# A macaron block (feed-forward, differential attention, feed-forward): the projection's place among TensorE's work of an attention step

## What was changed

In TensorE's step of attention the projection (its wait for psM and its three passes) is issued before the four transposes. Each instruction keeps its waits, and the other engines' programs are the same. Of the 64 slots' steps, the even ones from 0 to 54 have a projection of q or k and the odd ones from 1 to 7 one of the values; transposes begin with step 4.

```diff
             for i in range(ATTN_STEPS):
                 if i + 1 < SLOTS:
                     score(i + 1)
-                for past in turned_at(i):
-                    transpose_p(past)
                 if i in M_AT:
                     pe.wait_ge(*read(M_ORDER[M_ORDER.index(M_AT[i]) - 1]))
                     fill_m(M_AT[i])
+                for past in turned_at(i):
+                    transpose_p(past)
                 for kt, lag in enumerate(WEIGH):
                     if (g := pair_due(i, lag)) is not None:
                         weigh_v(g, kt)
```

## The program it belongs to

```python
x = x + 0.5 * ffn(layernorm(x))          # 8 experts, all applied: silu(x@wg) * (x@wu) @ wd, summed
x = x + attn(layernorm(x))
x = x + 0.5 * ffn(layernorm(x))

# attn, 16 heads, each with two score maps of depth 64:
Q = einsum('bse,hec->bhsc', X, Wq) + bq   # c = 128: two halves of 64
K = einsum('bse,hec->bhsc', X, Wk) + bk
V = einsum('bse,hed->bhsd', X, Wv) + bv
P = softmax(Q1 @ K1.T / 8) - lam * softmax(Q2 @ K2.T / 8)
O = P @ V
attn = layernorm(concat_heads(O) @ Wo + bo) * gamma + beta, times 0.2
```

## Baseline

| | us |
|---|---|
| time, median of 3 (lowest, highest) | 343.24 (340.29, 352.66) |
| the profiled execution's time | 341.69 |
| its span (slowest core; others from 335.6) | 339.5 |
| TensorE busy | 320.4 (94%) |
| VectorE busy | 262.9 (77%) |
| ScalarE busy | 259.4 (76%) |
| GpSimd busy | 218.1 (64%) |
| chain that ended last | TensorE 76%, VectorE 12%, ScalarE 4%, DMA 4% |

### One profiled run, no edit

One profiled execution on the slowest core, in us unless ns is written; L12 is line 12 of the kernel. 1 busy time (PEld: TensorE's weight loads), 2 busy tenths in 40 slices (PEclk: granted clock), 3 DMA queues, 4 the chain that ended last, 5 costly groups with the idle time before them and its releaser, 6 DMA issues.

```text
span 339.5 us, 5207 instructions; the slowest of 8 cores (335.6 to 339.5 us)
## 1 busy us (share of the span) xinstructions
PE 320.4 (94%) x1652; PEld 215.6 (64%) x1652; DVE 262.9 (77%) x496; ACT 259.4 (76%) x566; POOL 218.1 (64%) x203
## 2 busy tenths in 40 slices
PE   7779999999979899999999999999898999999996
PEld 7557788886745554555455555455456888888884
DVE  4446788986789988899988899888895676666663
ACT  3628888885579898898989999899963287777762
POOL 2406567796159798799999888889971135544510
PEclk9997999999999999999999999999999999999999
DMA  6177657631000030000030000000000002433000
GB/s 169 50 192 137 180 134 174 162 106 51 2 0 2 2 93 2 1 0 2 0 96 1 0 2 0 2 2 0 2 0 4 0 0 65 123 93 93 3 0 31
DMA packets 21532, 16.73 MB, mean 49 GB/s; under 512 B 3289, under 2 KB 17410, under 8 KB 21506
## 3 DMA queue, kind: packets, MB, share of 16 engines
q1 hardware_dynamic: 21506, 16.41, 18.2%
HBM read 16.14 MB, written 0.26 MB: 48 GB/s over the span
## 4 chain that ended last, share of the span: by engine, by line
PE 76%; DVE 12%; ACT 4%; DMA 4%; issue 2%; SPq 1%; POOL 0%; DVEq 0%; ACTq 0%
PE psA L893 13%; PE psO L919 8%; PE psA L35 8%; PE psA L36 8%; PE psA L39 8%; PE psT L910 7%; PE psY L35 5%; PE psY L39 4%; PE psY L36 4%; DMA raw_d<-in_L_ffn_Wd_dram 4%; DVE neg_max L548 3%; PE psM L35 3%; DVE e L555 2%; PE psM L39 2%; PE psM L36 2%
## 5 line engine op out<-in xcount | busy, mean ns | idle before, releaser
L548 DVE TENSOR_REDUCE neg_max<-psA 128x1 f32<-128x512 f32 x128 | 81.9, 681 | 10.5 <-PE psA L893 10.0
L734 ACT ACTIVATE e<-psA,neg_max 128x512 f32<-128x512 f32 x128 | 87.2, 695 | 3.1 <-DVE neg_max L548 2.8
L510 DVE TENSOR_TENSOR e<-psA,e 128x512 f32<-128x512 f32 x64 | 44.1, 691 | 42.7 <-ACT e L693 37.6
L428 POOL TENSOR_TENSOR e<-e 128x512 f32<-128x512 f32 x48 | 63.2, 1316 | 5.6
L693 ACT ACTIVATE e<-psA 128x512 f32<-128x512 f32 x64 | 38.2, 598 | 23.2 <-PE psA L39 22.4
L422 POOL TENSOR_SCALAR e<-e,recips 128x512 f32<-128x512 f32 x48 | 42.2, 879 | 18.6 <-DVE recips L552 18.5
L741 ACT ACTIVATE room<-psT 128x512 f32<-128x512 f32 x60 | 36.6, 610 | 9.3 <-PE psT L910 9.0
L402 POOL TENSOR_TENSOR wd_lo<-raw_d,wd_hi 128x512 fp32r<-128x512 f32 x15 | 19.7, 1315 | 31.9 <-ACT wd_hi L678 31.9
L402 POOL TENSOR_TENSOR wg_lo<-raw_g,wg_hi 128x512 fp32r<-128x512 f32 x15 | 22.1, 1473 | 27.8 <-ACT wg_hi L678 27.8
L910 PE MATMUL psT<-ident,e 128*128 128x128 f32 x240 | 39.3, 286 | 0.1
L910 PEld LDWEIGHTS psT<-ident,e 128*128 128x128 f32 x240 | 25.2, 140 | 21.9 <-issue 20.1
(11 more groups left out here) (178 smaller groups left out, 725.5 us busy)
## 6 DMA issues: line engine op xcount, KB each, us to landing
raw_g<-in_L_ffn_Wg_dram SPq DMA_DIRECT2D x16, 256.0 KB, 2.9
raw_u<-in_L_ffn_Wu_dram SPq DMA_DIRECT2D x16, 256.0 KB, 3.3
raw_d<-in_L_ffn_Wd_dram SPq DMA_DIRECT2D x16, 256.0 KB, 3.7
room<-in_L_attn_Wq_dram SPq DMA_DIRECT2D x4, 256.0 KB, 6.7
room<-in_L_attn_Wk_dram SPq DMA_DIRECT2D x4, 256.0 KB, 6.1
room<-in_L_attn_Wv_dram SPq DMA_DIRECT2D x2, 256.0 KB, 5.1
room<-in_L_attn_Wo_dram SPq DMA_DIRECT2D x2, 256.0 KB, 4.3
x_a<-in_L_attn_X_dram SPq DMA_DIRECT2D x2, 128.0 KB, 2.6
```

The lines of the kernel that those rows point to most:

```text
L428: nc.gpsimd.tensor_tensor(e1[:, i % E1], e1[:, i % E1], e2[:, i % E2], ALU.add).then_inc(probs_pool, 1)
L510: nc.vector.tensor_tensor(hid[:, g % 2], psU[g % 2], gate[:, g % 2], ALU.mult).then_inc(hid_done, 1)
L548: nc.vector.tensor_reduce(neg_max[:, i % E1, n:n + 1], psA[i % 2][:, n], axis=AX_X, op=ALU.max, negate=True).then_inc(max_done, 1)
L734: nc.scalar.activation(e, psA[i % 2][:, n], ACT.Exp, bias=neg_max[:, i % E1, n:n + 1], accum_out=sums[:, i % E1, n:n + 1]).then_inc(exp_do ...
```

## Timing with the edit

The edit cost 3.0% of the run time.

The changed kernel took 352.32 us (median of 4, 349.96 to 354.15), the kernel before, now with one more time, 347.95 us (median of 4, 340.29 to 352.99). In some executions of a kernel the cores of one die show a lower granted clock (about 0.91 in most of them) and the time is some per cent longer, so the ratio, and every time told from here on, leaves such executions out (of the kernel before, 352.66 and 352.99 us). The ratio is 1.0305, 95% interval 1.016 to 1.045: the change is slower, and it is not settled whether by more than 2%.

The account below looks back on a forecast made before the run. The prediction took attention to be bound by an almost tight ring of TensorE and ScalarE. 21 x 0.62 + 5 x 0.1 = 13.5 us, about 14.5 us with later scores, feed-forward untouched, gave 357.5 us, range 348 to 363.

Parts of the forecast that it names:

- the early projection profits nobody: In attention, the projection's result is there early, but ScalarE takes it only after the copy; 0.62 us lost per pair.
- this ring: TensorE and ScalarE in attention, scores waiting for exponentials two steps earlier: 4.42 us, almost tight against a 4.68 us pair.
- the pair shown: Two attention steps of the kernel before, 4.68 us, whose last score was said to wait for ScalarE.
- The delay per plain pair: Score two steps later, in pairs with projection and transposes: at 5.30 us against 4.68, so 0.62 us per pair.
- 21 such pairs: Of 26 attention pairs with projection and transposes, the 21 without output projection, each charged 0.62 us.
- The scores starting later behind the transposes than behind the projection: Attention scores start 0.58 us behind transposes, where the projection started 0.41 us behind; makes the sum about 14.5 us.
- Five pairs with an output projection: Attention pairs where the output projection also runs and TensorE's own work takes over 5.3 us: 0.1 us each.
- The sum: Loss in attention: 21 x 0.62 + 5 x 0.1 = 13.5 us, about 14.5 us with the later scores.
- The prediction's rival, that the copies have slack: ScalarE's copies have slack in most pairs, VectorE gets projections sooner: 345 us; chance of within 2% 0.14.

Follow-up runs that it names:

- the rounding first: Changed kernel, plus ScalarE takes the projection before copying the transposed probabilities; first to last score 156.92 us, two times, 342.25 and 343.69 us.

## Afterwards

### Why the prediction was right in direction and too high in size

**The main cause, as measured.** In attention two instructions of ScalarE stand in a fixed order, the copy of the transposes first and the rounding of the projection second. With TensorE's order turned round, the copy waits for transposes that stand behind the projection, and all that hangs on ScalarE comes later. ScalarE's idle time ahead of the copies went from 9.3 to 23.7 us, and the attention stage from 154.58 to 164.30 us, first to last score. With ScalarE's two turned round as well, under the same new order of TensorE, the stage took 156.92 us. So 7.38 of the 9.72 us come from the engine behind TensorE taking the two results in the other order; 2.34 stay, 0.95 of them in a single step.

**Where it comes out.** Two thirds of the loss lie in the 15 steps with transposes whose neighbour in front has a projection too (4 to 16, 49 and 52; with the change in those alone the stage lost 6.55 us). There the projection first waits until VectorE has read the previous one out of the bank that all projections share, and now the transposes wait too. That makes a loop: the transposes, ScalarE's copy of them, ScalarE's rounding of the projection, VectorE's low part, and TensorE's three passes of the next projection. It takes 3.44 us where the step took 2.53. The wait without the passes does not suffice: with the wait alone ahead of the transposes and the passes behind, the stage lost 1.86 us. The rest is in the steps where projections are two steps apart: 4.96 us a pair of steps against 4.68, by the ring from a score over projection, transposes, ScalarE's copy, rounding and exponentials to the score two steps later. With the change in these alone the stage lost 4.15 us, 1.18 of it in a single step (21), in which TensorE waited for VectorE's low part of the attention output.

**Step by step.**

- That the change is slower, because the transposes' copy comes first on ScalarE and the early projection profits nobody: right, and shown by turning ScalarE's order.
- That this ring was almost tight before the change, with a score that waited for ScalarE in the pair shown: wrong. The row that said so was a weight load's. The score's matmul had no idle time in front, and the product with the values had just ended (207.04 + 1.01 = 208.05 us, and the same 1.01 us without idle time at every such product). TensorE's own work set the 4.68 us. The ring was an estimated 0.90 + 0.75 + 2.56 = 4.21 us (score to transposes and transposes to copy from the kernel before, copy to the score after next from the changed one), some 0.47 us shorter.
- The delay per plain pair (a step with a projection and one without, no output projection), 0.62 us: mis-sized, 0.28 us measured. The new ring, from a score to the score after next, is 4.96 us, not 5.30. The piece from the copy to the score after next is 2.56 us, not 2.77 (the 2.77 held 0.21 of TensorE's work), the passes take 0.80 us ahead of the transposes, not 0.88, and the transposes to the copy 0.70, not 0.75.
- 21 such pairs, from step 4 on, all of one kind: wrong. The values' projections reach to step 15 and not to step 7, so the first 13 steps with transposes (4 to 16) all hold a projection. The wait for the bank, which moved with the passes, had no term in the sum; the steps in which it counts carry the larger part of the loss, 6.55 us with the change in them alone.
- The scores starting later behind the transposes than behind the projection: right, but small. TensorE's own time for such a step went from 2.19 to 2.23 us.
- Five pairs with an output projection at little cost, 0.1 us each: right in the cost, 0.03 to 0.06 us a pair (5.40 to 5.43 us against 5.37), but there are four of them.

The forecast was 357.5 us (348 to 363) and the time 352.32. The sum was 14.5 us and the stage lost 9.72. That the time lay in the range is in part luck: the term for the plain pairs was twice too large, and the term for the wait was missing. The forecast of more than 2% slower is neither confirmed nor refuted by the ratio of 1.0305 (1.016 to 1.045). The prediction's rival, that the copies have slack, was in part real: of the 0.80 us by which the projection delays the copy, 0.05 came back in a shorter way from transposes to copy, 0.47 was slack, and 0.28 was lost.

### What to carry to other kernels

When an engine's order of two results is changed, look at the order in which the next engine takes them: a result that is early is worth nothing if the consumer's program asks for the other one first. Move the wait together with the work in mind: a wait that stands in front of independent work lengthens every loop that runs through that work, and steps in which a shared bank is refilled back to back show it first. And read who ended a wait at the row of the matmul, not at that of its weight load; in the kernel before, 34.2 us of idle time stood ahead of the scores' weight loads and 0.3 us ahead of their matmuls.

### What the runs showed of the hardware that was not expected

Step 21 of attention took 2.49 us before, 2.73 with the full change, 3.67 with the change in the spaced steps alone and 3.44 with the rounding first. There TensorE waited, in the last two, 0.8 to 1.1 us for o_lo, VectorE's low part of the attention output. VectorE had been held up in instructions that did not change. With the change in the spaced steps alone these were a cast of 1.41 us (0.49 before) and a scaling of 0.87 us (0.56 before). The kernel with the rounding first, 144 to 148 us:

```profile
145.71 1.28 POOL L402 TENSOR_TENSOR wg_lo<-raw_g,wg_hi 128x512 fp32r<-128x512 f32 x1
145.74 1.54 DVE L555 TENSOR_SCALAR e<-e,recips,minus_lam 128x512 f32<-128x512 f32 x1
...
147.20 0.74 DVE L571 SCALAR_TENSOR_TENSOR o_lo<-psO,bv_s,o_hi 128x512 fp32r<-128x512 f32 x1
...
148.00 1.08 PE L919 MATMUL psO<-room,v_sb 128*64 128x512 f32 x4 [0.80 <-DVE o_lo L571]
```

VectorE's scaling (L555) takes 0.55 us in the median; started 0.03 us after an operation of GpSimd of 1.28 us, it took 1.54. In the kernel before, it started 0.23 us ahead of the same operation of GpSimd (146.94 and 147.17 us) and took 0.56 us, and GpSimd's took 1.46. So a shift by a few tenths of a us in one engine's work decides about 1 us on another. No run changed this by itself, and it is argued from the rows. The Trainium skill ("SBUF — State Buffer", section "SBUF: two separate sides") says that some operations of VectorE (in a mode with two ports, or with two inputs in SBUF) share a pair of SBUF ports with GpSimd as an exclusive lock: the one that starts first keeps it for its whole instruction. These rows agree with that, if the scaling is such an operation: 1.54 us is the 1.25 us that were left of GpSimd's instruction and about half of VectorE's own 0.55. Two other rows do not: the scaling started 0.03 us ahead of an operation of GpSimd in the kernel before (110.33 us) and 0.05 us ahead in the changed one (162.29 us), and it still took 1.60 and 1.62 us. With recorded starts so close, these rows leave open which of the two came first.
